# A fused attention and channel-mix layer on one core: another order at both ends, and the last half of a batch in quarters

## The chip, the cores and the metric

The kernel runs on one core of one Trainium2 chip. The metric is the device time in microseconds of one execution, the median of three runs. TensorE (PE) multiplies, VectorE (DVE) and GpSimd (POOL) work elementwise, ScalarE (ACT) evaluates functions, SyncE (SP) issues transfers; each engine takes its instructions strictly in order and waits on semaphores.

## What is computed

```python
x = L0_attn_x                      # (4, 1024, 128), fp32
x = x + layernorm(attn(layernorm(x)))
x = x + layernorm(ffn(layernorm(x)))

def attn(x):                       # 16 heads of 8 columns, one shared key and value head
    q = rope((x @ wq.T) in 16 heads);  k = rope(x @ wk);  v = x @ wv
    scores = q k^T / sqrt(8), causal
    return concat_heads(softmax(scores) @ v) @ wo.T

def ffn(x):                        # x_prev is x one token earlier
    xr = mu_r * x + (1 - mu_r) * x_prev;  xk = mu_k * x + (1 - mu_k) * x_prev
    return sigmoid(xr @ W_r.T) * (relu(xk @ W_k.T) ** 2 @ W_v.T)
```

## The kernel before

**Batches, groups, halves.** There are B = 4 batches of 1024 tokens. The 16 heads are worked in G = 4 groups of four, and in each group the queries in two halves of 512. For each group a first pass finds the maximum score of every query and head (`max`: a product on PE into a pair of banks `side_ps`, and one reduction on DVE, line 1286; 24 of them for a group, 8 for the first half). The maxima are split into bf16 parts on POOL (`m_split`), transposed on PE (`mT`), copied by ACT and moved by SP (`m_load`) beside the queries as further rows, so that the second pass gives scores with the maximum taken off. That pass is `unit` (line 997 on PE, exponential on ACT, line 1151, with a mask on POOL for blocks on the diagonal), and `pv` multiplies the exponentials with the values (line 1015) into one bank, `out_ps`. After a half of a group ACT copies this bank (`o_copy`, line 1158), and SP issues four transfers that move the four heads' rows from `o_out` to their place in `att` (line 951).

**Behind the attention**, each batch goes through a list of steps in pieces of tokens (`POST_KINDS`): `o_norm` (logarithm and exponential of the sums, lines 1165 and 1168), `o_mul` (829), the output product `y` (1117, copied in 1213), a layer norm, the residual `x1`, a second layer norm, the transpose `nT`, the token difference `diff`, `mix` (xr and xk), the gate `r`, `g_exp`, `g_ln`, `g_sum`, `g_out`, the squared branch `k` (product 1130, relu copy 1247) and `sq` (846), the product `f`, a layer norm and `out`. Pieces are two halves, and for the last batch 512, 256 and 256 tokens. For the last batch DVE does what POOL does otherwise.

**The order** isn't written by hand. `Planner` holds one queue of steps for each stream and takes from them by a model of costs and readiness; each engine's program is the resulting list walked in its order. Where PE would stand idle and `out_ps` isn't in use, the planner puts products of zeros in (`warm`, line 1062).

**The beginning**: both halves of batch 0 are loaded, normalised (823), transposed (1056) and projected to queries and keys (`qab`, 1102, and `kv`, 1069). The queries are turned and split in three bf16 parts (`q_split`: DVE lines 781, 785, 788, ACT 1255), the keys likewise on POOL (`k_split`, 803 to 810). The first group's queries are laid out by products (`q_sel`, 1090); the others go through DRAM (SP 901, 911).

Of the kernel before, what the change touches and what calls it, by code (L numbers as in the profile page):

```python
# [44 lines left out]
C_COLS = 1409  # L45
# [6 lines left out]
def main_units():  # L52

    out = []
    for qh in range(2):
        for kt in range(4 * (qh + 1)):
            width = HALF - P * max(0, kt - 4 * qh)
            if width <= HALF // 2:
                out += [(qh, kt, a, 0, 2, width) for a in range(2)]
            else:  # L60
                out += [(qh, kt, a, r, 1, width) for r in range(2) for a in range(2)]
    return out


UNITS = main_units()
# [14 lines left out]
DVE_JOBS = ("max", "qab", "kv", "f")  # L80
# [15 lines left out]

def place_in_set(i):

    at = 0
    while not first_of_set(i):  # L100
        i -= 1
        at += UNITS[i][4] * UNITS[i][5]
    return at


def heads_in_set(qh, kt):

    return [2 * r + un[2] for un in UNITS if un[:2] == (qh, kt) for r in range(un[3], un[3] + un[4])]


SECOND_HALF = min(i for i, un in enumerate(UNITS) if un[0] == 1)
# [9 lines left out]
def pv_parts(qh, kt):  # L121

    width = HALF - P * max(0, kt - 4 * qh)
# [3 lines left out]
def last_pv(b, g, qh):  # L127
    return ("pv", b, g, qh, 4 * qh + 3, pv_parts(qh, 4 * qh + 3)[-1])
# [6 lines left out]
def load_part(g):  # L135
# [3 lines left out]
POST_KINDS = ("o_norm", "o_mul", "y", "y_stats", "y_rstd", "y_norm", "x1", "x1_stats", "x1_rstd", "x1_norm",  # L139
              "nT", "diff", "mix", "r", "g_exp", "g_ln", "g_sum", "g_out", "k", "sq", "f", "f_stats", "f_rstd", "f_norm", "out")  # L140
PROJECTIONS = (("kv", ()), ("qab", (0,)), ("qab", (1,)))
MOVES = ("q_store", "q_load")
EITHER = ("x_norm", "o_mul", "y_norm", "x1", "x1_norm", "diff", "mix", "g_sum", "sq", "f_norm", "out")


def on_dve(e):

    return e[0] in EITHER and (e[1] == 0 if e[0] == "x_norm" else e[1] == B - 1)

# [5 lines left out]

def streams(b):

    pv = []
    for g in range(G):
        for qh in range(2):  # L160
            pv += [("pv", b, g, qh, kt, c) for kt in range(4 * qh + 4) for c in pv_parts(qh, kt)]
            pv.append(("o_copy", b, g, qh))
# [3 lines left out]
             + [("qab", b, 0), ("qab", b, 1), ("kv", b)] + [("prepare", 0)] * (b == 0),  # L166
# [5 lines left out]
        "max": [("max", b, g, i) for g in range(G) for i in range(len(MAX_JOBS))],  # L172
        "close": [e for g in range(G) for h in range(2) for e in
# [1357 lines left out]
```

## Time and profile before

| | us |
|---|---|
| median of 3 runs | 520.12 (519.93 to 526.24) |
| profiled execution, its own time | 518.27 |
| its span, first to last instruction | 516.5 |
| PE busy in it, of this products of zeros | 478.4, 33.7 |
| DVE, ACT, POOL busy | 411.8, 398.5, 284.5 |

The profile's time is 1.8 us over its span and 1.9 us under the median. Busy times of matmuls are modelled, so a PE shown busy isn't PE at its peak.

### The profile page before, as it was taken

What the parts mean: (1) busy time and instruction counts of PE and PEld (TensorE: products, weight loads), DVE (VectorE), ACT (ScalarE), POOL (GpSimd) and SP (SyncE); (2) the same over time, 40 slices, a digit from 0 to 9 for tenths busy, and PEclk for the clock granted to TensorE, in tenths of its full rate; (3) what the DMA queues carried; (4) which work ended last, traced back from release to release, by engine and by line L of the source; (5) the groups of instructions that cost most, each with busy time, mean ns of one, the idle gap of its engine ahead of it and who ended that gap; (6) DMA issues with size and microseconds to landing.
All of it is one profiled execution on the core that took longest, in us unless ns stands there. A gap on an engine that the chain in (4) does not pass through costs nothing.

```text
span 516.5 us, 13274 instructions
## 1 busy us (share of the span) xinstructions
PE 478.4 (93%) x5088; PEld 200.1 (39%) x5094; DVE 411.8 (80%) x755; ACT 398.5 (77%) x853; POOL 284.5 (55%) x462
## 2 busy tenths in 40 slices
PE   8779799999999999999999999999998999998884
PEld 3323333333334443443344343443343434433342
DVE  3679879998889898889888889898899898700586
ACT  2215268889898887989697999898989898889553
POOL 2325703145456888688647886757166977580200
PEclk9999759999999999999999999999999999999998
DMA  4192074110008302101157002010000010020001
GB/s 143 23 236 40 13 171 78 23 48 18 5 21 190 79 3 54 53 14 33 33 117 150 16 5 61 3 42 26 20 6 20 4 54 13 13 55 20 10 1 41
DMA packets 23311, 25.23 MB, mean 49 GB/s; under 512 B 3985, under 2 KB 16529, under 8 KB 23249
## 3 DMA queue, kind: packets, MB, share of 16 engines
q1 hardware_dynamic: 19552, 22.56, 18.8%
q10 hardware_dynamic: 3696, 1.84, 1.2%
q8 instruction: 40, 0.66, 0.6%
q14 instruction: 23, 0.18, 0.1%
HBM read 11.41 MB, written 8.39 MB: 38 GB/s over the span
## 4 chain that ended last, share of the span: by engine, by line
PE 69%; DVE 11%; ACT 8%; issue 6%; DMA 3%; POOL 1%; SPq 1%; POOLq 0%; ACTq 0%; DVEq 0%
PE out_ps L1015 27%; PE score_ps L997 16%; PE side_ps L1035 12%; DVE neg_part L1286 6%; ACT probs L1151 5%; PE score_ps L1117 3%; PE side_ps L1102 2%; ACT o_out L1158 1%; DMA xin<-x 1%; PE side_ps L1117 1%; PE side_ps L1040 1%; PE score_ps L1130 1%; DMA att<-o_out 1%; DVE neg_max L1286 1%; PE score_ps L1047 1%
## 5 line engine op out<-in xcount | busy, mean ns | idle before, releaser
L1151 ACT ACTIVATE probs<-score_ps 128x512 f32<-128x512 f32 (+2 forms) x640 | 315.7, 559 | 47.5 <-PE score_ps L997 42.7
L1286 DVE TENSOR_REDUCE neg_part<-side_ps 128x2 f32<-128x1024 f32 (+7 forms) x256 | 240.3, 985 | 28.2 <-PE side_ps L1035 25.6
L1015 PE MATMUL out_ps<-probs,v 128*32 128x256 f32 (+1 forms) x2560 | 184.5, 370 | 7.3 <-ACT o_out L1158 6.0
L997 PE MATMUL score_ps<-qs,k 51*128 51x512 bf16 (+2 forms) x640 | 141.3, 366 | 4.3 <-ACT probs L1151 3.5
L1035 PE MATMUL side_ps<-k,qs 48*128 48x512 bf16 (+7 forms) x768 | 129.7, 327 | 10.7 <-DVE neg_part L1286 5.7
L1382 POOL TENSOR_SCALAR_AFFINE_SELECT probs<-probs 128x512 f32<-128x512 f32 x128 | 80.5, 636 | 96.8 <-ACT probs L1151 90.0
L1286 DVE TENSOR_REDUCE neg_max<-side_ps 128x2 f32<-128x128 f32 (+7 forms) x128 | 91.7, 753 | 16.8 <-PE side_ps L1040 15.9
L997 PEld LDWEIGHTS score_ps<-qs,k 51*128 51x128 bf16 x640 | 42.3, 94 | 104.4 <-ACT probs L1151 72.4
L1015 PEld LDWEIGHTS out_ps<-probs,v 128*32 128x32 f32 x2560 | 54.2, 108 | 68.3 <-issue 42.9
L1035 PEld LDWEIGHTS side_ps<-k,qs 48*128 48x128 bf16 x768 | 38.8, 94 | 67.4 <-DVE neg_part L1286 29.6
L1040 PE MATMUL side_ps<-sel 64*128 64x64 bf16 x512 | 54.5, 193 | 0.0
L1062 PE MATMUL out_ps<-warm_src 128*128 128x512 bf16 x130 | 33.7, 405 | 2.6 <-POOL warm_src L1365 1.4
L1040 PEld LDWEIGHTS side_ps<-sel 64*128 64x128 bf16 x512 | 28.8, 97 | 10.0 <-issue 1.0
L1430 POOL TENSOR_TENSOR rstd<-var_eps,minus_half 128x4 f32<-128x4 f32 x24 | 25.0, 1044 | 2.0
L1158 ACT ACTIVATE o_out<-out_ps 128x512 f32<-128x512 f32 x32 | 19.4, 606 | 4.2 <-PE out_ps L1015 4.2
L829 DVE TENSOR_TENSOR recip<-att,recip 128x256 f32<-128x256 f32 (+1 forms) x3 | 1.4, 509 | 25.5 <-ACT recip L1168 25.5
L783 POOL CAST m_parts<-neg_max 128x16 bf16<-128x16 f32 x32 | 6.3, 196 | 27.3 <-DVE neg_max L1294 16.2
L1062 PEld LDWEIGHTS out_ps<-warm_src 128*128 128x128 bf16 x136 | 13.6, 104 | 18.9 <-issue 5.0
L1102 PE MATMUL side_ps<-xnT,w 128*64 128x512 f32 x64 | 15.1, 601 | 0.5 <-ACT xnT L1208 0.4
L1201 ACT ACTIVATE m_rows<-score_ps 48x128 bf16<-48x128 bf16 x32 | 8.5, 264 | 8.5 <-PE score_ps L1047 8.5
L1255 ACT ACTIVATE q_parts<-rot_a 128x512 bf16<-128x512 f32 x8 | 5.1, 634 | 12.7 <-DVE rot_a L781 6.5
L1315 DVE TENSOR_TENSOR rot_a<-side_ps,c 128x512 f32<-128x512 f32 x8 | 5.5, 692 | 10.8 <-PE side_ps L1102 10.8
(104 smaller groups left out, 460.8 us busy)
## 6 DMA issues: line engine op xcount, KB each, us to landing
qs<-q_rows_dram SPq DMA_DIRECT2D x16, 288.0 KB, 5.8
att<-o_out SPq DMA_DIRECT2D x128, 32.0 KB
q_rows_dram<-q_parts SPq DMA_DIRECT2D x8, 384.0 KB, 4.1
q_rows_dram<-q_parts SPq DMA_DIRECT2D x8, 256.0 KB, 4.6
xres<-x SPq DMA_DIRECT2D x4, 512.0 KB, 4.5
xin<-x ACTq DMA_DIRECT2D x7, 256.0 KB, 3.3
out<-xn SPq DMA_DIRECT2D x7, 256.0 KB, 2.3
qs<-q_rows_dram SPq DMA_DIRECT2D x12, 96.0 KB, 3.2
```

The source lines that it names most:

```text
L997: nc.tensor.matmul(take_slot(e, n * width), k[rows, b % 2, kt * P:(kt + 1) * P], queries(b, rows, g, qh, r, n, width), start=True, stop=True)\
L1015: last = nc.tensor.matmul(out_ps[32 * j:32 * j + VW, HALF - width + c0:HALF - width + c1], v[:, b % 2, kt, :], probs[:, set_of(end) % P_RI ...
L1035: last = nc.tensor.matmul(ps[:, a, 0:n], qs[rows, b % 2, g, h, at:at + 2 * QT], k[rows, b % 2, k0:k1], start=True, stop=not own_keys)
L1040: last = nc.tensor.matmul(ps[:, a, n - QT:n], row_sel[rows, :], key_mask[rows, :], start=False, stop=True)
L1062: nc.tensor.matmul(out_ps[:, :], warm_src[:, 0:P], warm_src[:, :], start=True, stop=True)
L1102: last = nc.tensor.matmul(ps[64 * h:64 * h + 64, n, :], w[:, col + 64 * r:col + 64 * r + 64], xnT[:, half_cols(h)], start=True, stop=True)
L1117: last = nc.tensor.matmul(ps[:, t * P:(t + 1) * P], src[:, cols(e)][:, t * P:(t + 1) * P], w[:, col:col + D], start=True, stop=True)
L1151: nc.scalar.activation(probs[:, set_of(e) % P_RING, at:at + n * width], slot_of(e, n * width), ACT.Exp, scale=SCALE).then_inc(slot_done, 1)
L1158: nc.scalar.activation(o_out[:, qh, :], out_ps[:, :], ACT.Copy).then_inc(o_copied, 1)
L1286: nc.vector.tensor_reduce(out=dst.rearrange("p (a t) -> p a t", a=2)[:, :, t % 8], in_=pair_of(e)[:, :, 0:k1 - k0], axis=mybir.AxisListTyp ...
L1382: nc.gpsimd.affine_select(out=d, in_=d, pattern=[[0, 4], [1, P]], compare_op=ALU.is_ge, fill=0.0, base=0, channel_multiplier=-1).then_inc( ...
L1430: nc.gpsimd.tensor_tensor(out=rstd[:, s, 0:n], in0=var_eps[:, s, 0:n], in1=minus_half[:, 0:n], op=ALU.pow).then_inc(ln_rstd[0], 1)
```

## The change

**At the end.** For the last batch `halves(b)` puts the streams in another order: groups 0 and 1 as before, then the first halves of groups 2 and 3, then their second halves. So the first 512 tokens are complete ahead of two second halves. The last half (group 3, second half) is split in two quarters (`BLOCKS` 2 and 3): the scores and products of its first 256 queries come first, then those of its last 256, both into `out_ps`. Its four heads aren't moved by SP: ACT copies a quarter (`o_part`), and two products with a constant (`C_PICK`) lay outputs and sums in 32 partitions of a pair of banks (`o_sel`), from which ACT takes logarithm and exponential and DVE the product. The other three groups' rows of such a piece are normalised ahead, from `att`, on 96 partitions.

**In the steps behind the attention** `mix` is two steps with a semaphore each (`mix_r`, `mix_k`), and `k` and `sq` stand behind `g_exp` instead of behind `g_out`. The last norm and sum of the last batch's first half go to POOL. The last batch's pieces are queued last first.

**At the beginning** keys are projected before queries, the products of `q_sel` wait part by part, batch 1 is loaded as soon as its buffer is free, and `after()` names steps that must stand ahead of others. `m_split` is one step of four instructions. The residual's load waits for the first group's second `m_load`. The products of zeros may go to a free bank of `score_ps` too, and their number is worked out with a slower clock up to 6.5 us.

**Planner constants**: `PV_SETS` 0 to 100, `AHEAD` of ACT 0 to 500 and of SP 1000 to 200, `NEAR` 50 to 100, which hold for the whole program. The same products and exponentials of data are made in all; only their cuts and order differ in the last half.

```diff
+BLOCKS = ((0, 4), (4, 8), (4, 6), (6, 8))
...
-UNITS = main_units()
+GROUP_UNITS = len(main_units((0, 1)))
+UNITS = main_units((0, 1)) + main_units((2, 3))
...
+LAST = (B - 1, G - 1, 1)
+LATE = 2
+
+def by_parts(b):
+    return range(1, len(pieces(b))) if b == B - 1 else range(0)
+
+def blocks_of(b, g, h):
+    return (2, 3) if (b, g, h) == LAST else (h,)
...
+POOL_LAST = (("f_norm", B - 1, 0), ("out", B - 1, 0))
...
+def halves(b):
+    late = LATE if b == B - 1 else G
+    return ([(g, h) for g in range(late) for h in range(2)] + [(g, h) for h in range(2) for g in range(late, G)])
...
-    for g in range(G):
-        for qh in range(2):
-            pv += [("pv", b, g, qh, kt, c) for kt in range(4 * qh + 4) for c in pv_parts(qh, kt)]
-            pv.append(("o_copy", b, g, qh))
+    for g, h in halves(b):
+        for q in blocks_of(b, g, h):
+            pv += [("pv", b, g, q, kt, c) for kt in range(BLOCKS[q][1]) for c in pv_parts(q, kt)]
+            pv.append(("o_copy", b, g, h) if q == h else ("o_part", b, q - 1))
...
-        "x_load": lambda: [("x_norm", b - 1, e[2])] + [("max", 0, 0, X1_AFTER)] * (b == 1),
+        "x_load": lambda: [("x_norm", b - 1, e[2])],
...
-        "xres_load": lambda: [("x1", b - 1, 1)] if b else [("q_load", 0, h, 1) for h in range(2)],
+        "xres_load": lambda: [("x1", b - 1, 1)] if b else [("m_load", 0, 0, 1)],
...
-DVE_LEAD, ACT_LEAD, PV_LEAD, PV_SETS, SMALL_LEAD = 1200, 1500, -500, 0, 0
+DVE_LEAD, ACT_LEAD, PV_LEAD, PV_SETS, SMALL_LEAD, LATE_LEAD = 1200, 1500, -500, 100, 0, 0
-AHEAD = {"act": 0, "dve": 0, "pool": 1000, "sp": 1000}
+AHEAD = {"act": 500, "dve": 0, "pool": 1000, "sp": 200}
-NEAR, FEED, PV_RANK, SMALL_RANK = 50, 500, 0, 350
-X_GATE, X1_AFTER = -2, 0
+NEAR, FEED, PV_RANK, SMALL_RANK = 100, 500, 0, 350
+X_GATE, X1_AFTER, STATS1_AFTER = -2, 16, 23
...
+                elif kind == "o_sel":
+                    ps = take_pair(e)
+                    pe.wait_ge(part_copied, upto("o_part", ("o_part",) + e[1:]))
+                    for i in range(2):
+                        last = nc.tensor.matmul(ps[P - 32:P, i, 0:count(e) * P],
+                                                c[:, C_PICK + 32 * i:C_PICK + 32 * (i + 1)],
+                                                o_out[:, 1, in_half(e)], start=True, stop=True)
+                    last.then_inc(pair_ready, 1)
```

**Where it moves instructions.** First PE's row at the very beginning, up to the first products of the maximum pass (`score_ps<-c,xn` are the transposes, `side_ps<-xnT,w` the queries, `side_ps<-w,xnT` keys and values, `score_ps<-q_parts,sel` is `q_sel`). Before:

```order
L1062 MATMUL out_ps<-warm_src 128x512 x31
L1056 MATMUL score_ps<-c,xn 128x128 x8
L1062 MATMUL out_ps<-warm_src 128x512 x2
L1102 MATMUL side_ps<-xnT,w 64x512 x8
L1069 MATMUL side_ps<-w,xnT 128x40 x8
L1062 MATMUL out_ps<-warm_src 128x512 x14
L1080 MATMUL score_ps<-sel,k_parts 128x128 x8
L1090 MATMUL score_ps<-q_parts,sel 128x512 x9
L1035 MATMUL side_ps<-k,qs 128x64 x2
```

The same place after the change:

```order
L1162 MATMUL out_ps<-warm_src 128x512 x16
L1152 MATMUL score_ps<-c,xn 128x128 x8
L1162 MATMUL out_ps<-warm_src 128x512 x2
L1171 MATMUL side_ps<-w,xnT 128x40 x8
L1204 MATMUL side_ps<-xnT,w 64x512 x8
L1162 MATMUL out_ps<-warm_src 128x512 x6
L1182 MATMUL score_ps<-sel,k_parts 128x128 x8
L1162 MATMUL out_ps<-warm_src 128x512 x15
L1192 MATMUL score_ps<-q_parts,sel 128x512 x6
L1131 MATMUL side_ps<-k,qs 128x64 x2
```

Fifteen products of zeros ahead of the transposes are gone, keys stand before queries, and three of the nine `q_sel` products that stood ahead of the first maximum product stand behind it.

DVE's row in the same place, from the last split of the queries on (`neg_max` and `neg_part` are reductions of the maximum pass, `stats` the norm of batch 1, `rot_` and `krot_` the projections). Before:

```order
L788 TENSOR_TENSOR q_parts<-rot_b,q_parts 128x8x64 x2
L1286 TENSOR_REDUCE neg_max<-side_ps 128x2 x8
L1269 BN_STATS stats<-xin 128x6 x4
L1273 BN_AGGR mv<-stats 128x2 x4
L1269 BN_STATS stats<-xin 128x6 x4
L1273 BN_AGGR mv<-stats 128x2 x4
L1286 TENSOR_REDUCE neg_part<-side_ps 128x2 x15
L1315 TENSOR_TENSOR rot_a<-side_ps,c 128x512
```

After the change:

```order
L876 TENSOR_TENSOR q_parts<-rot_b,q_parts 128x8x64 x2
L1397 BN_STATS stats<-xin 128x6 x4
L1401 BN_AGGR mv<-stats 128x2 x4
L1414 TENSOR_REDUCE neg_max<-side_ps 128x2 x8
L1414 TENSOR_REDUCE neg_part<-side_ps 128x2 x16
L1397 BN_STATS stats<-xin 128x6 x4
L1401 BN_AGGR mv<-stats 128x2 x4
L1414 TENSOR_REDUCE neg_max<-side_ps 128x2
L1422 TENSOR_TENSOR neg_max<-neg_part 128x16
```

The 24 reductions of the first group now stand in one row, with no projection of batch 1 between them.

PE's row at the end, from the last products of data with `v` on (`w,recip` is `y`, `w,xr` is `r`, `shift,w` is `k`, `o_out,c` is `o_sel`). Before:

```order
L1015 MATMUL out_ps<-probs,v 32x128 x4
L1062 MATMUL out_ps<-warm_src 128x512 x15
L1124 MATMUL score_ps<-c,xn 128x128 x4
L1062 MATMUL out_ps<-warm_src 128x512 x13
L1117 MATMUL score_ps<-w,xr 128x128 x4
L1117 MATMUL score_ps<-w,recip 128x128 x4
L1130 MATMUL score_ps<-shift,w 128x512
L1062 MATMUL out_ps<-warm_src 128x512 x15
L1117 MATMUL side_ps<-w,k_relu 128x128 x4
```

After the change:

```order
L1111 MATMUL out_ps<-probs,v 32x128 x4
L1162 MATMUL out_ps<-warm_src 128x512
L1211 MATMUL side_ps<-o_out,c 32x256 x2
L1162 MATMUL out_ps<-warm_src 128x512 x5
L1229 MATMUL score_ps<-w,recip 128x128 x2
L1162 MATMUL out_ps<-warm_src 128x512 x7
L1236 MATMUL score_ps<-c,xn 128x128 x2
L1162 MATMUL out_ps<-warm_src 128x512 x8
L1229 MATMUL score_ps<-w,xr 128x128 x2
```

What follows the last product with `v` was all of the first half's channel mix and both quarter pieces; now it is the last quarter piece and the rest of the one before it.

## Rows read from the trace of the kernel before

**Rows 1.** Stretches of the span: length, busy us and instructions by engine, granted clock, DMA.
```profile
0.00:40.70 40.70, 32.97 (x178) 14.47 (x181) 23.34 (x66) 9.43 (x18) 12.23 (x27) 0.96 0.54 137
40.70:67.50 26.80, 22.38 (x194) 9.58 (x192) 23.79 (x33) 10.86 (x23) 15.41 (x26) 0.83 0.10 22
67.50:75.50 8.00, 7.66 (x52) 2.19 (x52) 5.64 (x7) 5.24 (x11) 0.00 (x0) 0.51 0.79 190
75.50:445.60 370.10, 358.29 (x4162) 147.46 (x4162) 328.06 (x534) 324.87 (x690) 239.37 (x384) 1.00 0.19 43
445.60:483.80 38.20, 33.99 (x398) 13.41 (x397) 7.60 (x33) 33.24 (x72) 17.52 (x26) 1.00 0.12 30
483.80:516.50 32.70, 23.11 (x117) 12.95 (x120) 23.34 (x86) 14.82 (x44) 0.00 (x0) 0.93 0.08 21
```

**Rows 2.** The same stretches, products of zeros alone (line 1062): PE, weight loads, clock, DMA.
```profile
0.00:40.70 40.70, 19.12 (x67) 7.18 (x70) 0.96 0.54 137
...
483.80:516.50 32.70, 14.58 (x63) 6.38 (x66) 0.93 0.08 21
```

**Rows 3.** Timeline of the beginning: start, us, engine, line, operation, idle before and releaser.
```profile
1.40 9.65 PE L1062 MATMUL out_ps<-warm_src 128*128 128x512 bf16 x31 [1.40 <-POOL warm_src L1365]
...
6.57 2.11 DVE L823 TENSOR_SCALAR xn<-xin,mv,rstd 128x128 f32<-128x128 f32 x8
...
12.75 3.65 PE L1102 MATMUL side_ps<-xnT,w 128*64 128x512 f32 x16 [0.40 <-ACT xnT L1208]
...
16.34 1.98 PE L1069 MATMUL side_ps<-w,xnT 128*128 128x40 f32 x16
...
17.72 0.68 DVE L781 TENSOR_TENSOR rot_a<-rot_a,rot_b 128x512 f32<-128x512 f32 x1
...
19.59 1.92 DVE L785 TENSOR_TENSOR rot_b<-rot_a,q_parts 128x512 f32<-128x512 f32 x2
...
21.43 1.83 DVE L788 TENSOR_TENSOR q_parts<-rot_b,q_parts 128x512 bf16<-128x512 f32 x2
...
27.52 0.62 DVE L1286 TENSOR_REDUCE neg_max<-side_ps 128x2 f32<-128x128 f32 x2 [4.26 <-PE side_ps L1040]
...
35.96 0.87 DVE L1269 BATCH_NORM_STATS2 stats<-xin 128x6 f32<-128x128 f32 x4 [1.53 <-DMA xin<-x]
```

**Rows 4.** The page's groups, maximum pass on DVE: count | busy us, mean ns | idle before.
```profile
L1286 DVE TENSOR_REDUCE neg_part<-side_ps 128x2 f32<-128x1024 f32 (+7 forms) x256 | 240.3, 985 | 28.2 <-PE side_ps L1035 25.6
...
L1286 DVE TENSOR_REDUCE neg_max<-side_ps 128x2 f32<-128x128 f32 (+7 forms) x128 | 91.7, 753 | 16.8 <-PE side_ps L1040 15.9
```

**Rows 5.** Timeline: the first group's maxima are joined, moved, and used by the second half's units.
```profile
57.78 0.31 DVE L1294 TENSOR_TENSOR neg_max<-neg_part 128x16 f32<-128x16 f32 x1
...
63.62 1.51 SPq L943 DMA_DIRECT2D qs<-m_rows  x2
...
67.54 0.62 PE L997 MATMUL score_ps<-qs,k 51*128 51x512 bf16 x2
```

**Rows 6.** Timeline of the end, from the last copy of `out_ps` to the last instruction.
```profile
483.77 0.60 ACT L1158 ACTIVATE o_out<-out_ps 128x512 f32<-128x512 f32 x1 [1.39 <-PE out_ps L1015]
...
488.85 0.42 ACT L1165 ACTIVATE recip<-att 128x256 f32<-128x256 f32 x1
...
493.36 0.67 ACT L1213 ACTIVATE y<-score_ps 128x256 f32<-128x256 f32 x2
...
505.43 1.03 PE L1130 MATMUL score_ps<-shift,w 128*128 128x256 f32 x4
...
513.80 0.43 DVE L850 TENSOR_TENSOR xn<-ff,x 128x256 f32<-128x256 f32 x1
```

**Rows 7.** The chain that ended last, two of its pieces: start, us, what.
```profile
494.03 0.52 ACT gate_abs L1232
...
501.35 0.79 DVE stats L1269 x4
```

More of the change, by code:

```diff
@@ L284, in needs @@
         "g_out": lambda: [("g_sum",) + own, ("f",) + before],
-        "k": lambda: [("mix",) + own, ("f",) + before],
+        "k": lambda: [("mix_k",) + own, ("f",) + before],
         "sq": lambda: [("k",) + own],
@@ L384, in ready @@
             t = max(t, self.done[n])
+        if any(n not in self.done for n in after(e)):
+            return None
         if e[0].endswith("_stats") and len(self.stats) >= LN_SLOTS:
@@ L432, in take @@
                 self.slots += 1
-            if e[0] == "o_copy" and engine == "act":
+            if e[0] in ("o_copy", "o_part") and engine == "act":
                 self.out_free = t
@@ L470, in order @@
                         heads.append((max(t, now), n))
-            assert heads, [q[0] for q in queues.values() if q]
+            if not heads:
+                others = [(max(self.ready(q[0]), self.free[steps(q[0])[0][0]]), rank, q)
+                          for rank, q in enumerate(queues.values())
+                          if q and gate(q[0]) <= self.units and self.ready(q[0]) is not None]
+                e = min(others, key=lambda x: x[:2])[2].pop(0)
+                self.take(e)
+                out.append(e)
+                continue
             e = queues[self.choose(heads, queues)].pop(0)
-            if self.idle_bank():
-                n = int((self.ready(e) - self.free["pe"] - WARM_GAP) // WARM)
-                if n > 0 and steps(e)[0][0] == "pe":
-                    out.append(("warm", self.n_warm, n))
+            if steps(e)[0][0] == "pe":
+                warm = self.warm(self.ready(e) - self.free["pe"])
+                if warm:
+                    out.append(warm)
                     self.n_warm += 1
-                    self.take(out[-1])
+                    self.take(warm)
             self.take(e)
@@ L481, in order, with warm @@
         return out
-    def idle_bank(self):
-        return not self.set_free or ("o_copy", B - 1, G - 1, 1) in self.done
+    def warm(self, gap):
+        own_bank = not self.set_free or ("o_part", B - 1, len(LAST_PIECES) - 1) in self.done
+        if not own_bank and (self.slots < S_RING or self.slot_free[self.slots % S_RING] > self.free["pe"] - SLOT_GAP):
+            return None
+        n, time = 0, 0.0
+        while True:
+            one = WARM if self.free["pe"] + time > COLD_END else 2 * WARM
+            if time + one > gap - (WARM_GAP if own_bank else SLOT_GAP):
+                return ("warm", self.n_warm, n, time, -1 if own_bank else self.slots) if n else None
+            n, time = n + 1, time + one
     def choose(self, heads, queues):
@@ L704, in upto, with m_split_upto @@
             return each * (plan.n[kind, e] + 1)
+        def m_split_upto(half, step):
+            return 4 * plan.n["m_split", ("m_split",) + half] + step
         def upto_either(e):
@@ L1376, in do @@
                     _, b, g, i = e
-                    qh, kt, width = UNITS[i][0], UNITS[i][1], UNITS[i][5]
-                    if kt < 4 * qh or not last_of_set(i):
+                    width = UNITS[i][5]
+                    if not (on_diagonal(i) and last_of_set(i)):
                         return
```

319 lines of the change are left out of this document (193 added, 126 removed).

## The prediction, made before the changed kernel ran

> **What bounds the kernel now.** I read the span in stretches first, to see which engine is full where [rows 1]. From 75.5 to 445.6 us PE is busy 358.29 of 370.1, DVE 328.06, ACT 324.87: PE is the bound there, with 11.8 us idle in all. At 445.6 the maximum pass is over, DVE has next to nothing to do, and PE (33.99) and ACT (33.24 of 38.20) share the bound until the last product with `v` at 483.8. The last 32.7 us are a chain: of PE's 23.11 busy us 14.58 are products of zeros [rows 1, 2]. The first 40.7 us are the other thin place: 32.97 busy, of it 19.12 zeros, so 13.85 us of useful work. Then the timelines, to see what the chains at both ends are made of. At the start thirty-one products of zeros hold PE until 11.05, though the normalised input is ready at 6.57 + 2.11 = 8.68; the first reduction of the maximum pass comes at 27.52 [rows 3]; the first group's maxima are joined at 57.78 and used at 67.54 [rows 5]. From 67.5 to 75.5 the granted clock is 0.51, the lower level (1.2 GHz), after a stretch at 0.83 in which PE was busy 22.38 of 26.8 us [rows 1]. At the end, 5.1 us pass from the start of the last copy of `out_ps` (483.77) to the first use of what SP moved (488.85), and the last addition ends at 514.23, 2.3 us ahead of the span's end [rows 6].
>
> **The beginning.** Sixteen of the thirty-one products of zeros by their mean take 5.0 of the 9.65 us [rows 3]; the first may be slower ones, so PE is free between 6.4 and 8.7, ahead of the last input, and the projections start near 10.0 instead of 12.75. Keys first cost 1.98 us on the way [rows 3], so the queries' projection ends at 10.0 + 1.98 + 3.65 = 15.7 against 16.40 before, and its DVE steps and the splits, 7.0 us from there to 23.26 before, bring q_parts to about 22.0 (the keys' three DVE steps no longer stand among them). Gain here 1.3 us. From q_parts to the first reduction 4.26 us pass before [rows 3], in which the keys' transposes and seven to nine of `q_sel`'s products stand; the transposes are now done while the splits run, and two thirds of the first `q_sel` products too. Bounds: no less than a product, a copy and a maximum product (1.5 us), no more than 4.26; I take 1.8. First reduction at 23.8, 3.7 us earlier. The norm statistics of batch 1 ahead of it (1.25 us on DVE) lie in this wait.
>
> The reductions of one group take (240.3 + 91.7) / 16 = 20.75 us [rows 4]. Before, 30.3 us lie between the first one and the join: a stall for batch 1's input (its statistics come at 35.96) and its projections on PE and DVE [rows 3, 5]. Now they stand in one row, so the join comes at 23.8 + 20.75 + 1.25 (statistics) + 1.2 of gaps = 47.0, and the second half's units, which waited 9.76 us for the split, the transpose and SP before [rows 5], some 8.8 us behind it (POOL has a norm of batch 1 ahead of the split), at 55.8 against 67.54. That is 11.7 us, but not all is won: by then PE has not done batch 1's projections (5.6 us by [rows 3]), its keys' transposes (1.0) and four reductions' products (1.8), which follow while PE is the bound. Left: 11.7 − 8.4 = **3.3 us**.
>
> The clock: 7.66 busy us between 67.5 and 75.5 are done at half rate [rows 1] and would take 3.8. The changed program has thirteen products of zeros in free `score_ps` banks where the stretch before this one had none. If PE keeps 2.4 GHz, 3.8 us come back, less 0.7 for such products standing in the way of ready work: **3.1**. If not, 0 or a little below. I take the first, since the first 40.7 us with their 19.12 of zeros are at 0.96. Beginning together: −6.4 (−2.5 to −8).
>
> A rule of the Trainium skill bears on the splits. In the trace two DVE steps that run beside POOL's split of the keys take 1.92 us, while one of the same width without it takes 0.68 [rows 3]. The page GPSIMD Engine Reference, section Specifications, says that GpSimd shares its SBUF interfaces with VectorE and contends when the DVE instruction has two SBUF inputs. By that rule, with which the rows agree so far, keys first would end POOL's work before these steps and the first reduction would come 4 × 0.28 = 1.1 us sooner still; the two kinds of step differ in data type too, so I leave the sum as it is.
>
> **The middle** gets other planner constants. They change the order among ready steps, not the work. Bounds: all 11.8 idle us can't go; I take 0, ±3.
>
> **Before the last product with `v`.** Two things are put ahead of it. (a) The order of halves leaves 52 units behind the last maximum product instead of 62, and 132 products with `v` instead of 164: 42 products more for PE inside its bound stretch, at 33.99 / 398 = 0.085 us each, **+3.6** (2.5 to 4). (b) Behind the pass, ACT loses ten exponentials and gains the first half's remaining eight copies and functions and the first quarter's and the other groups' logarithms: 79 instructions for 72, at 33.24 / 72 = 0.46 us 3.2 us more, of which the shorter ones (96 and 32 partitions wide, 256 long) take less; I count 2.4. ACT has 5.0 us of idle time there [rows 1] and PE 4.2, spread over waits for each other, which this work partly fills: **+1** (0 to 3). What hides it is that idle time; without it the full 3 us would show. POOL, idle at the end of before, takes the first half's last norm and sum, off the path.
>
> **After it.** 32.7 us before. The SP move is replaced: copy 0.4, two `o_sel` products, logarithm and exponential, a DVE product. The nearest row for `o_sel` is the fp32 product with 256 columns, 1.03 us for two [rows 6]. Then `y` and its copy: in all 1.1 + 0.9 + 0.5 + 0.6 + 0.5 with the first copy's 0.6 is 4.2 us to the end of y's copy, against 494.03 − 483.8 = 10.2 before. From there before takes 20.2 us to 514.23 [rows 6] with two quarters side by side and the first half's mix among them. The first half's own steps stand on that chain with 0.52 us of `gate_abs` and 0.79 of `stats` [rows 7] and, with its other gate steps and square, about 3.3; the doubled steps of the second quarter cost about 2, and `k` beside the gate takes the relu copy, the square and the product, 1.2 us between them, off it, against 0.3 added to the gate. I take 14.8 + 1.4 for what the quarter before still mixes in (its DVE steps stand between), so 16.2. Last, 2.3 to the end. Sum 4.2 + 16.2 + 2.3 = 22.7, so **−10.0** (−7.5 to −11.4).
>
> The Trainium skill's page DMA: Bandwidth & Descriptors, section "Anatomy of one DMA — SWDGE (gpsimd) path", gives a fixed part of about 2.0 us for a DMA. By it alone, taking the four moves away would save 2 us, and the end would be 2.5 us less good; the trace has 5.1 for copy, four issues and landing [rows 6], and it decides.
>
> **Sum.** −6.4 + 0 + 3.6 + 1 − 10.0 = −11.8 us. The profiled execution of 518.27 goes to 506.5, its span of 516.5 to 504.7; the median is 1.85 above that execution, so 520.12 becomes **508.3**.
>
> **Rivals.** *Given back* (chance 0.27): the clock falls all the same and the end of the main part is limited by ACT in full. Then the beginning gives −3, (b) costs 3, and the last chain, with both quarters on one DVE, 24.5: −3 + 3.6 + 3 − 8.2 = −4.6, 515.5. For it: ACT is busy 33.24 of 38.2 already [rows 1]. Against: the filler products. *More* (0.15): PE's idle time in the middle shrinks by 3 because the maximum pass leads by more, and (b) hides: 503.5. *Slower* (0.05): the new constants pull products with `v` ahead of ready scores. Each then holds PE's queue, with all score and maximum products behind it, until an exponential or a mask is done, and DVE and ACT wait for those. It decides from 0.74 us per group on: 16 groups × 0.74 = 11.8, that is when the idle time of the 370 us doubles; at 1 us it is 524.3. Against: the cuts and tile shapes in steady state are as before. *No effect at the start* (inside the first rival): tables or weights land too late for the earlier projections; the first reduction then stays near 27 and 3.7 us of the 6.4 go.
>
> **How the numbers follow.** The forecast (0.53) covers 505.5 to 512. Range 503 to 516: it takes in the better case from 503 and nearly all of the first rival. A change under 2% (10.4 us, here 509.7) is about what a measurement of this kernel can't tell from none. Of the forecast's 0.53 some 0.40 lies under 509.7, with the better case's 0.15 that is 0.55 for faster; 0.42 within; 0.03 slower, over half of the slower case.
>
> **What would show it.** First reduction near 23.8, join near 47, second half's units near 56, full clock between 55 and 76; the maximum pass ending near 442.8 (−6.4 + 3.6); last product with `v` near 482; 22.7 us behind it. It would be wrong if PE idled much more than 12 us in the middle, if the last stretch came out at 25 or more, or if the clock fell in another place.

## The result: 0.7 per cent, where 2.3 were forecast

The changed kernel takes **518.02 us** (median of 20 executions, 515.25 to 523.61) against 521.89 for the kernel before on the same chips (20 executions). The ratio is 0.9931, with a 95% interval of 0.9909 to 0.9954: a gain, but outside the forecast range of 503 to 516. Here and below a ratio and its interval leave out executions more than 1.5% above the fastest of the same kernel. The profiled execution took 516.81 us, its span is 515.0 at a mean granted clock of 0.964; the one of before had 518.27, 516.5 and 0.976.

Both ends came out close to the forecast. First the beginning, to be read against [rows 3] and [rows 5]. Columns: start, us, engine, line, what, count, idle before and releaser.

```profile
1.40 6.56 PE L1162 MATMUL out_ps<-warm_src 128*128 128x512 bf16 x16 [1.40 <-POOL warm_src L1500]
...
10.68 1.95 PE L1171 MATMUL side_ps<-w,xnT 128*128 128x40 f32 x16 [0.35 <-ACT xnT L1336]
12.56 3.65 PE L1204 MATMUL side_ps<-xnT,w 128*64 128x512 f32 x16
...
18.80 1.47 DVE L873 TENSOR_TENSOR rot_b<-rot_a,q_parts 128x512 f32<-128x512 f32 x2
20.58 0.69 DVE L876 TENSOR_TENSOR q_parts<-rot_b,q_parts 128x512 bf16<-128x512 f32 x1 [0.31 <-ACT q_parts L1383]
21.59 0.69 DVE L876 TENSOR_TENSOR q_parts<-rot_b,q_parts 128x512 bf16<-128x512 f32 x1 [0.31 <-ACT q_parts L1383]
...
23.77 1.86 DVE L1414 TENSOR_REDUCE neg_max<-side_ps 128x2 f32<-128x128 f32 x4 [0.29 <-PE side_ps L1136]
...
48.74 0.17 DVE L1422 TENSOR_TENSOR neg_max<-neg_part 128x16 f32<-128x16 f32 x1
```

First reduction 23.77 (forecast 23.8, before 27.52), join (the first group's maxima put together) 48.74 (forecast 47.0, before 57.78), second half's units at 57.62 (forecast 55.8). Then the end, against [rows 6].

```profile
493.67 0.38 ACT L1287 ACTIVATE o_out<-out_ps 128x256 f32<-128x256 f32 x1 [1.25 <-PE out_ps L1111]
...
494.43 1.05 PE L1211 MATMUL side_ps<-o_out,c 128*32 128x256 f32 x4
...
495.58 0.38 ACT L1293 ACTIVATE recip<-side_ps 32x256 f32<-32x256 f32 x1 [0.61 <-PE side_ps L1211]
...
496.43 0.43 DVE L1464 TENSOR_TENSOR recip<-side_ps,recip 32x256 f32<-32x256 f32 x1 [1.73 <-ACT recip L1296]
...
497.68 0.38 ACT L1341 ACTIVATE y<-score_ps 128x256 f32<-128x256 f32 x1 [1.28 <-PE score_ps L1229]
```

From the last product with `v` (493.6) to the copy's end 4.5 us (forecast 4.2), to the end of the span 21.4 (forecast 22.7, before 32.7).

What lies between did not. These are stretches cut at the join, the end of the last reduction and the last product with `v`: length, then busy us of PE, PEld, DVE, ACT, POOL, clock, DMA share and GB/s. First before, then the changed kernel.

```profile
57.78:445.60 387.82, 372.97 (x4262) 152.37 (x4262) 342.44 (x553) 332.79 (x705) 246.71 (x401) 0.98 0.20 45
445.60:483.70 38.10, 33.99 (x398) 13.41 (x397) 7.50 (x33) 33.20 (x71) 17.52 (x26) 1.00 0.12 30
```
```profile
0.00:48.70 48.70, 43.59 (x268) 16.99 (x271) 34.84 (x78) 15.26 (x31) 10.20 (x27) 0.89 0.42 108
48.70:452.70 404.00, 386.97 (x4383) 159.21 (x4385) 348.02 (x560) 338.53 (x718) 259.23 (x413) 0.97 0.20 46
452.70:493.60 40.90, 35.98 (x351) 15.11 (x350) 17.40 (x64) 35.55 (x80) 15.18 (x23) 0.96 0.08 21
493.60:515.00 21.40, 13.19 (x65) 6.83 (x65) 13.43 (x53) 9.10 (x30) 3.34 (x3) 0.94 0.09 25
```

From join to last product with `v` it is 425.9 us before and 444.9 after; forecast were 482 − 47 = 435.0. Finer stretches of the changed kernel show where.

```profile
75.50:112.80 37.30, 34.55 (x422) 13.03 (x421) 32.98 (x54) 28.97 (x64) 21.12 (x37) 1.00 0.26 67
112.80:120.20 7.40, 7.20 (x56) 2.13 (x48) 4.24 (x5) 5.32 (x11) 2.61 (x3) 0.54 0.46 124
...
160.60:167.40 6.80, 6.80 (x52) 2.79 (x53) 4.16 (x15) 2.89 (x8) 5.52 (x11) 0.53 0.10 24
167.40:226.70 59.30, 53.67 (x580) 21.16 (x580) 48.81 (x80) 47.75 (x102) 41.61 (x62) 0.99 0.38 80
226.70:233.40 6.70, 6.66 (x50) 2.48 (x52) 4.96 (x20) 4.23 (x8) 5.50 (x7) 0.56 0.06 15
233.40:445.60 212.20, 207.91 (x2452) 87.52 (x2448) 185.78 (x300) 190.25 (x405) 151.40 (x234) 1.00 0.16 38
```

The clock is at its lower level three times, where [rows 1] had 1.00 from 75.5 to 445.6. Twice PE stood still just before, for the maxima's rows (`m_rows`). In the kernel before, PE has no such wait between 75 and 450 us; what it waits for most there, with the longest single wait at the end:

```profile
PE out_ps L1015 <- ACT o_out L1158: 4.0, 8, 0.7
```

The wait at 222 us in the changed kernel, seen on PE, on SP, and on ACT, which copies the awaited maxima:

```profile
221.55 0.64 PE L1111 MATMUL out_ps<-probs,v 128*32 128x256 f32 x8
226.71 0.61 PE L1090 MATMUL score_ps<-qs,k 51*128 51x512 bf16 x2 [4.52 <-DMA qs<-m_rows]
```
```profile
203.27 6.27 SPq L990 DMA_DIRECT2D q_rows_dram<-q_parts  x6
209.65 3.24 SPq L1040 DMA_DIRECT2D att<-o_out  x4
213.00 3.67 SPq L1000 DMA_DIRECT2D qs<-q_rows_dram  x8
216.72 4.55 SPq L1032 DMA_DIRECT2D qs<-m_rows  x4
```
```profile
212.99 0.26 ACT L1329 ACTIVATE m_rows<-score_ps 48x128 bf16<-48x128 bf16 x1
...
217.52 0.73 SPq L1032 DMA_DIRECT2D qs<-m_rows  x1
```

SP issues eight loads of batch 2's queries (four of 288 KB, four of 96) and right behind them four transfers of maxima, 6 KB each: two for the second half of the group that PE is working on, then two for the group after it. PE's unit waits for the first two only. Their rows are ready at 213.25 (212.99 + 0.26), SP comes to them at 216.72, 3.5 us later, and has issued both at 218.25 (217.52 + 0.73); PE goes on at 226.71, 8.5 us after that, with the DMA engines busy all the while (share 1.05 or more in each us from 216 to 224). Batch 2's queries are first used at the start of its maximum pass, 16 maximum jobs further on in the order; the 6 KB are wanted at once.

```profile
101.70 7.19 SPq L990 DMA_DIRECT2D q_rows_dram<-q_parts  x6
108.94 1.63 SPq L1032 DMA_DIRECT2D qs<-m_rows  x2
```

The first stop is alike: the maxima, ready at 103.25, are behind batch 1's stores and leave at 108.94, and PE stands still for 1.96 us until 111.93.

### The profile page after: what moved, and what is told of

It reads as the page before. It is cut to its first block, busy times and chain, and to the rows that moved or that the text cites. A ratio compares the mean times of both kernels' runs of the same rounds, so it can differ in the third digit from the quotient of the medians.

```text
span 515.0 us, 13248 instructions
## 1 busy us (share of the span) xinstructions
PE 479.7 (93%) x5063; PEld 198.1 (38%) x5070; DVE 413.7 (80%) x752; ACT 398.4 (77%) x858; POOL 288.0 (56%) x465
## 4 chain that ended last, share of the span: by engine, by line
PE 69%; DVE 11%; ACT 9%; issue 6%; DMA 3%; POOL 2%; SPq 0%; ACTq 0%; DVEq 0%; POOLq 0%
PE out_ps L1111 26%; PE score_ps L1090 16%; PE side_ps L1131 11%; ACT probs L1263 6%; DVE neg_part L1414 5%; PE score_ps L1229 3%; PE side_ps L1204 3%; DMA qs<-m_rows 2%; PE score_ps L1242 1%; PE side_ps L1136 1%; PE side_ps L1229 1%; PE side_ps L1171 1%; ACT o_out L1270 1%; PE out_ps L1162 1%; DVE stats L1397 1%
## 5 line engine op out<-in xcount | busy, mean ns | idle before, releaser
L1111 PE MATMUL out_ps<-probs,v 128*32 128x256 f32 (+1 forms) x2560 | 186.6, 374 | 5.1 <-ACT o_out L1270 4.3
L1131 PE MATMUL side_ps<-k,qs 48*128 48x512 bf16 (+7 forms) x768 | 132.7, 328 | 5.7 <-DVE neg_part L1414 2.3
L1162 PE MATMUL out_ps<-warm_src 128*128 128x512 bf16 x85 | 25.7, 439 | 2.5 <-POOL warm_src L1500 1.4
L918 POOL TENSOR_TENSOR recip<-att,recip 128x512 f32<-128x512 f32 x6 | 7.6, 1272 | 15.0 <-ACT recip L1281 15.0
L1397 DVE BATCH_NORM_STATS2 stats<-xin 128x6 f32<-128x128 f32 x32 | 6.9, 278 | 9.4 <-DMA xin<-x 9.4
L1162 PEld LDWEIGHTS out_ps<-warm_src 128*128 128x128 bf16 x88 | 8.9, 109 | 14.0 <-issue 6.5
L1401 DVE BATCH_NORM_AGGREGATE mv<-stats 128x2 f32<-128x6 f32 x128 | 12.5, 158 | 1.2
L891 POOL TENSOR_TENSOR krot_a<-krot_a,krot_b 128x128 f32<-128x128 f32 x4 | 1.8, 454 | 20.8 <-DVE v L1459 20.8
```

The lines of the kernel that those rows point to most:

```text
L1111: last = nc.tensor.matmul(out_ps[32 * j:32 * j + VW, at + c0:at + c1], v[:, b % 2, kt, :], probs[:, set_of(end) % P_RING, n * width + c0:n ...
L1131: last = nc.tensor.matmul(ps[:, a, 0:n], qs[rows, b % 2, g, h, at:at + 2 * QT], k[rows, b % 2, k0:k1], start=True, stop=not own_keys)
L1162: nc.tensor.matmul(bank, warm_src[:, 0:P], warm_src[:, :], start=True, stop=True)
```

## The experiments

**Was it the planner's numbers, keys first, or the order of halves?**

e1: `PV_SETS 0`, `AHEAD` act 0 and sp 1000, `NEAR 50`, as before the change.

> The changed kernel with the planner's four numbers put back (PV_SETS 0, AHEAD act 0 and sp 1000, NEAR 50); keys first stay for every batch. Theory A (keys first for every batch push the queries' moves on SP into the loads of maxima that units wait for): the moves stay late, so at least one of the two waits for qs<-m_rows stays, 515 to 519 us. Theory B (the new numbers cost what is missing in the middle): the waits and the half-rate stretches between 110 and 232 us go, 508 to 511 us. Theory C (the clock would have fallen somewhere in any order): about 517 us, half-rate stretches at other places.

0.9925 (0.9884 to 0.9965), 519.69 us, profiled at 0.973. Both long waits on `m_rows` are gone (1.6 us in all remain between 75 and 450 us), the time is the same: theory B's 508 to 511 is out. Between the join and the last product with `v`, half rate costs 5.1 us in this trace, for 11.9 in the changed kernel's, but PE is idle for 25.3, for 21.9, and its work is 411.9 us, for 408.9 (the terms are those of the table further down).

e2: projections in the old order in batches 1 to 3.
```
-    return [("kv", b), ("qab", b, 0), ("qab", b, 1)]
+    return [("kv", b), ("qab", b, 0), ("qab", b, 1)] if b == 0 else [("qab", b, 0), ("qab", b, 1), ("kv", b)]
```


> The changed kernel with the order of projections put back for batches 1 to 3 (queries, then keys); batch 0 keeps its keys first. Theory A: q_load of batches 1 to 3 leaves 14 to 60 maximum jobs earlier, no wait of a unit for qs<-m_rows, the half-rate stretches behind them go too: 6.5 us of waits and 3 to 9 us of clock, 507 to 511 us. Theory B: nothing of the kind, 516 to 519 us. Theory C: the waits go, the clock falls elsewhere, 512 to 514 us.

1.0051 (1.0018 to 1.0085). e3 is e1 and e2 together.

> The changed kernel with both put back: the planner's four numbers, and queries before keys in batches 1 to 3. Theory A: as e2, 507 to 511 us. Theory B: 508 to 511 us and e2 clearly above it. Theory C: 512 to 514 us.

1.0116 (1.0066 to 1.0166). Theory A falls as I had put it: earlier queries do not help. In e2 one wait for `m_rows` stays (2.1 us), in e3 there are two (5.5 us), though the queries' moves leave earlier. The plan is drawn anew from the first projections of batch 1 on in e2, and from its 50th step on in e1 and e3; that other things collide there is likely, but I have not followed it up.

e4: `LATE = G`, the plain order of halves.

> The changed kernel with the last batch's order of halves as before (first half, second half of each group: LATE = G); quarters of the last half and products of zeros as in the change. By the prediction's term (a) for the end, the order of halves costs 3.6 us of PE work ahead of the end of the maximum pass and 1 us of ACT, and gives the first half's own steps (about 4 to 6 us) cover in the last chain: this kernel ends its pass 3.6 us sooner and has a longer last chain, net +1 to +4 us against the changed kernel, 519 to 522 us. Rival: the cover is worth nothing, since ACT is the bound there, -1 to 0 us, 517 to 518.

0.9977 (0.9943 to 1.0011), 522.23 us. The last product with `v` ends at 494.25, as in the changed kernel (493.6, and 495.2 in its second trace), and the chain behind it takes 27.2 us in place of 21.4. So the order of halves gives some 5.8 us behind the last product in these traces, and 0.5% (2.4 us) by the ratios. e4's plan is the changed kernel's for its first 1538 of 1902 steps (344 of the 384 maximum jobs), so up to there the two differ only as two executions do. The maximum pass ends 6.1 us later in its trace (458.8 against 452.7), not 3.6 us sooner; half rate takes 3.4 us more up to there. And its plan leaves 52 units behind the last maximum product, as many as the changed kernel's, where e6 below, with the new order of halves, leaves 60: the ten units of the prediction's term (a) are not the order of halves' doing.

**Other rivals.** e5 holds the moves back inside the plan, so that the planner orders all that follows anew.
```
+            ("q_store", 1, 0): [("m_load", 0, 2, 1)], ("q_store", 1, 1): [("m_load", 0, 2, 1)],
+            ("q_load", 2, 0, 0): [("m_load", 1, 2, 1)], ("q_load", 2, 0, 1): [("m_load", 1, 3, 0)],
+            ("q_load", 2, 1, 0): [("m_load", 1, 2, 1)], ("q_load", 2, 1, 1): [("m_load", 1, 3, 0)]
```


> The changed kernel, but SP gets the queries' stores of batch 1 behind the load of the second half's maxima of group 2, and the queries' loads of batch 2 behind the loads of maxima of groups 2 and 3 that units wait for; what follows is planned anew. Theory A2 (PE's stops at 110 and 222 us, 2.0 and 4.5 us, come from the maxima's rows standing behind the queries' moves on SP, and each stop is followed by 6.8 us at half rate, 3.4 us of work): both stops and both half-rate stretches go, 6.5 + 6.8 = 13.3 us less at most; 505 to 510 us. Theory C2 (what is freed there comes back as another stop, since all the same moves must be made within the same batch): a stop on q_load or on the maxima at another place, 514 to 519 us.

0.9960 (0.9927 to 0.9992). Both stops are gone and the mean clock of its executions is 0.972 in place of 0.963, and yet nothing is gained. I first took this as the end of the theory of the stops. It was the other way round, as e9 shows: the new plan had brought losses of its own. In its trace, again between join and last product with `v`, half rate costs 3.4 us for 11.9, but the work is 415.2 us for 408.9 and zeros 3.8 for 2.2.

e6: the new end with the old beginning and the old numbers. The three lines that matter:
```
-    return [("kv", b), ("qab", b, 0), ("qab", b, 1)]
+    return [("qab", b, 0), ("qab", b, 1), ("kv", b)]
...
-COLD_END, PE_START = 6500, 1400
+COLD_END, PE_START = 0, 0
```


> The new end alone: the changed kernel with the old beginning (queries before keys in all batches, no steps held back, no products of zeros in score banks, batch 1's input and projections early) and the planner's four old numbers. If the end is worth what the prediction gave it (-10.0 + 4.6 = -5.4 us): ratio 0.990, about 517.5 us. If the end is worth its full 10 us, 513 us, and then the new beginning gives nothing or costs. If the new end is worth nothing by itself, 521 to 523 us and the 0.7 percent are the beginning's.

1.0042 (1.0009 to 1.0074): slower than before, although its last chain takes 23.1 us. Its trace has 441.4 us between join and last product with `v`, for 425.9 before: idle 24.1 for 19.0, half rate 15.2 for 8.5, work 402.1 for 398.5.

e7: no products of zeros in `score_ps`.

> The changed kernel without the thirteen products of zeros in free score banks; nothing else in the order changes. If they are what keeps the clock up in the first 75 us: more half-rate time there (10 us more, 5 us of work), 521 to 524 us. Rival: PE stands still around them in any case and they only stand in the way, 516 to 519 us.

0.9926 (0.9889 to 0.9964). Over all twelve executions the median is 521.13 against 523.0 (0.9964), and the mean clock 0.948, lower than that of any other kernel here. So these products (thirteen in the beginning, three more in the middle; all sixteen are gone) do hold the clock up; what they give is about 2 us in the medians of all executions (0.9964 against 518.02 / 521.89 = 0.9926), within the spread of 515 to 530, and nothing by the ratios.

e8: batch 1's input and projections not held back.

> The changed kernel with batch 1's input, statistics, transposes and projections no longer held back until the first group's maxima are joined: they come after 8 maximum jobs instead of 43, and the queries' moves of batch 1 leave after 20 to 29 jobs instead of 78 to 85. If holding them back is what the beginning gains by: the join later than 48.7 us by 5 to 8 us, 520 to 523 us. If holding them back costs more in the middle (stop at 110 us, half rate behind it) than it gives: 511 to 515 us.

1.0018 (0.9982 to 1.0054). First reduction 30.11, join 58.61: holding batch 1 back is what brings the join forward. Its waits on `m_rows` are longer too, 9.7 us in all for 6.7, so not all of the 0.9% against the changed kernel is the join's.

e10: the new beginning with the old end (`LATE = G`, no quarters, heads moved by SP).

> The new beginning alone: the changed kernel with the old end (halves in plain order, the last half in one piece, its heads moved by SP); the planner's new numbers and the squared branch beside the gate stay. The end's chain is then 28 to 33 us in place of 21.4. If the two parts add up (new end alone measured 1.0042, both 0.9931): this one below 0.9931, which can't be with a longer end. If the parts don't add up because each order of steps meets other stops and another clock in the middle: 519 to 526 us, ratio 0.995 to 1.008.

1.0101 (1.0053 to 1.0149); the last chain takes 37.1 us. Next to 0.9931, the new end is worth 1.7% (8.9 us) on the new beginning; by the medians of all executions, 525.80 / 523.40 = 1.0046 next to 0.9926, it is 1.2%. This is a clean comparison: like e4, e10 keeps the changed kernel's plan for 1538 steps. By e6 the new beginning is worth 1.1% on the new end, though e6 has the old numbers too. Each part gains in its place, and each alone is slower than the kernel before. For e10 the reason is in its trace: it has the changed kernel's middle with both of its stops (1.8 and 4.6 us) and the long chain behind. e6 has a middle of its own, as have e1, e2, e3, e5 and e8: an edit at the beginning or to the planner's numbers draws the rest anew.

**The stops by themselves.** e9 lets the planner run and then moves entries of SP alone, so that every other engine keeps the changed kernel's order.
```
+    for moved, behind in (([("q_store", 1, h) for h in range(2)], ("m_load", 0, 2, 1)),
+                          ([("q_load", 2, h, part) for h in range(2) for part in range(2)], ("m_load", 1, 2, 1))):
+        out = [e for e in out if e not in moved]
+        n = out.index(behind) + 1
+        out[n:n] = moved
```


> The changed kernel with only SP's order touched: every other engine's order is the changed kernel's own. SP gets the stores of batch 1's queries behind the load of the second half's maxima of group 2, and the loads of batch 2's queries behind those of the second half of group 2, which were 2.0 and 4.5 us late before. Theory A3 (the two stops cost their length and the half-rate stretches behind them): PE's stops at 110 and 222 us are gone or under 1 us, mean clock up by 0.01 or more, 511 to 514 us, ratio 0.98 to 0.985. Theory C3 (PE only loses there what another engine loses later anyway, and the planner's new order in e5 was not what ate the gain): ratio 0.990 to 0.996.

**0.9736** (0.9686 to 0.9787), 508.07 us (median of 6): faster than both kernels by more than either forecast of it. SP and the stretches:

```profile
211.25 1.52 SPq L1038 DMA_DIRECT2D qs<-m_rows  x2
212.88 3.74 SPq L1006 DMA_DIRECT2D qs<-q_rows_dram  x8
```
```profile
52.10:444.30 392.20, 381.56 (x4386) 157.63 (x4386) 347.96 (x560) 338.60 (x719) 259.63 (x413) 1.00 0.21 47
444.30:484.20 39.90, 35.12 (x352) 14.94 (x350) 17.34 (x63) 35.38 (x80) 15.17 (x23) 1.00 0.08 22
```

The maxima leave 5.5 us earlier, the queries' loads at the same time as before (213). No wait on `m_rows` is left on PE between 75 and 450 us, and after 69 us the clock doesn't fall until the last two us. (One of 2.4 us stands at 37 us, in the beginning, where the changed kernel's first trace has 0.2 and its second 1.5.) This is e9's execution with the highest clock, 0.982; the mean of its six is 0.972.

e13 and e14 move one set each.

> The changed kernel, SP's order alone, and only one set moved: the loads of batch 2's queries behind the load of the second half's maxima of group 2. If each stop costs by itself: this one takes the stop of 4.5 us at 222 us and the half-rate stretch behind it, 4.5 + 3.4 = 7.9 us at most, ratio 0.978 to 0.984. If the gain of e9 is from the first move and what follows it: 0.990 to 0.994.

> The changed kernel, SP's order alone, and only the stores of batch 1's queries moved behind the load of the second half's maxima of group 2. If each stop costs by itself: the stop of 2.0 us at 110 us and the half-rate stretch behind it go, 2.0 + 3.4 = 5.4 us at most, ratio 0.982 to 0.990. If only the second stop matters: 0.991 to 0.994.

e13: 0.9782 (0.9735 to 0.9828), 512.43 us; e14: 0.9838 (0.9794 to 0.9882), 514.42 us. Either set gives part of it, and each ratio lies in the range forecast for the case that each stop costs by itself. The intervals overlap, so I don't rank the two.

e15 leaves both waits in place and puts 8 and 18 products of zeros ahead of the two waiting units.
```
+    for index, unit, zeros in ((9001, ("unit", 0, 2, SECOND_HALF[0]), 8), (9002, ("unit", 1, 2, SECOND_HALF[0]), 18)):
+        n = out.index(unit)
+        slots = sum(e[0] in ACT_JOBS for e in out[:n])
+        out.insert(n, ("warm", index, zeros, 0.0, slots))
```


> The changed kernel with 8 and 18 products of zeros put into a score bank just ahead of the two units that wait (1.7 and 3.9 us of them); both waits stay. If the clock falls because PE stands still there: no half-rate stretch at 112 and 225 us, 3.4 us of work each come back, up to 6.8 us less what the products stand in the way: ratio 0.981 to 0.989. If it falls for another reason, or the products only delay: 0.993 to 0.998.

0.9781 (0.9736 to 0.9826), mean clock of its executions 0.979, the highest here; over all six executions the median is 512.40 against 522.14 (0.9813). On PE, and the stretches around both stops:

```profile
219.82 4.06 PE L1167 MATMUL score_ps<-warm_src 128*128 128x512 bf16 x18
224.12 0.39 PE L1095 MATMUL score_ps<-qs,k 51*128 51x512 bf16 x2 [0.23 <-DMA qs<-m_rows]
```
```profile
112.50:120.50 8.00, 7.40 (x72) 2.82 (x70) 5.57 (x7) 5.45 (x11) 5.39 (x7) 1.00 0.36 91
...
160.60:167.40 6.80, 6.80 (x65) 2.98 (x64) 4.56 (x16) 4.55 (x11) 5.79 (x13) 1.00 0.10 24
...
224.00:233.40 9.40, 8.93 (x104) 3.44 (x104) 8.69 (x20) 8.37 (x17) 8.76 (x11) 1.00 0.07 15
```

(This is the trace of one of its longer executions, with a span of 513.9.) The unit still waits for the same rows; only PE doesn't stand still meanwhile, and the clock stays at its higher level in both places. 26 products without any use are worth 1.5% (1.1% over all executions). How much of this is the clock no trace shows: in this one it is down at 51 to 59 and 280 to 288 us instead, and half rate costs 10.2 us in the middle, for 11.9.

For the longer stop the falling clock is shown to follow from PE standing still. Seven traces have a stop of 4.2 to 5.0 us near 225 us (both of the changed kernel, e4, e7, e8, e10 and e14), and in all seven the clock falls there; of the ten traces without it only e1's has a fall at that place. For the stop of some 2 us it is not: the clock falls behind it in three traces (the changed kernel's first, e2, e13) and not in four (its second, e4, e7, e10). The page TensorE: Matmul & The Clock Gate of the Trainium skill, section "HAM oscillation — how this bites in real kernels", ties a clock that falls again and again to waits for DMA; for the longer stop the traces agree.

**The same instructions once more.** e11 and e12 are second traces of the two kernels.

> The changed kernel once more, unchanged, for a second trace of the same instructions. If the order alone decides where the clock falls: half-rate stretches at 24 to 36, 112 to 120, 160 to 168, 225 to 234 us again. If it differs from one execution to the next: other stretches or lengths, and a span that differs by 0.32 us for each us at half rate.

> The kernel before once more, for a second trace of it. The prediction took its stretch from 75.5 to 511 us, at full clock in the first trace (mean clock 0.976), for its usual state. Its other executions have a mean clock of 0.965, some 12 us more at half rate: one to three stretches of 3.4 or 6.8 us in the middle or at the start are to be seen here. If the first trace was typical: none in the middle.

Stretches of e11, then of e12:

```profile
40.70:57.60 16.90, 15.33 (x130) 4.90 (x129) 14.86 (x25) 5.20 (x12) 9.60 (x16) 0.83 0.04 9
57.60:75.50 17.90, 16.09 (x151) 6.47 (x150) 14.95 (x21) 12.12 (x24) 4.05 (x11) 0.90 0.11 32
...
110.00:125.00 15.00, 12.48 (x145) 5.36 (x144) 12.35 (x28) 11.67 (x25) 8.69 (x12) 1.00 0.60 141
...
225.00:235.00 10.00, 6.85 (x52) 2.49 (x52) 5.48 (x21) 4.24 (x9) 6.93 (x10) 0.66 0.21 35
```
```profile
155.00:175.00 20.00, 19.15 (x217) 8.80 (x213) 17.32 (x34) 15.50 (x35) 15.08 (x27) 0.92 0.81 168
```

518.39 and 522.38 us. Where the clock falls differs from one execution to the next: e11 has it down at 39 to 47 and 63 to 68 us, where the first trace had 1.00, and its shorter stop (at 114 us) isn't followed by a fall this time, while the longer one is. The kernel before has two falls in its middle this time (172 and 400 us), 3.4 us at half rate each, as expected.

## Why the prediction was wrong, step by step

**The beginning's work** held for the first reduction: 23.8 and 23.77. The join, forecast at 47.0, came at 48.74; but in the eight traces that share this beginning (the changed kernel's two, e4, e9, e10, e13, e14, e15) it lies between 48.5 and 52.1, so the first trace was on the lucky side and the forecast up to 5 us early. Of the first part, the four DVE steps beside POOL's split took 1.92 + 1.83 = 3.75 us before [rows 3] and 1.47 + 0.69 + 0.69 = 2.85 now, when POOL's split is over (at 16.6). That is 0.9 us, against the 1.1 that the prediction worked out by the rule of the Trainium skill (GPSIMD Engine Reference, Specifications) and left out of its sum: the trace agrees with the rule.

**"The clock: 3.1"** failed. The first trace did keep 2.4 GHz between 40.7 and 75.5 us, as forecast, but e11, of the same instructions, did not. And it fell where I had counted nothing at all. Besides, I priced before's stretch from 67.5 to 75.5 alone; 40.7 to 67.5 at 0.83 in [rows 1] was another 9.1 us at half rate.

**"The middle: 0, ±3"** failed, and it is the step that decides. From join to last product with `v`, in us of PE's time, each from the stretches shown (idle is length less busy; half the time at the lower level, which I read in slices of 1.5 us; zeros are line 1162's):

| | before | changed | e9 |
|---|---|---|---|
| length | 425.9 | 444.9 | 432.1 |
| idle | 19.0 | 21.9 | 15.4 |
| half of the time at half rate | 8.5 | 11.9 | 1.7 |
| products of zeros | 0 | 2.2 | 3.0 |
| the rest, work | 398.5 | 408.9 | 412.0 |

Work was forecast to rise by 8.4 + 3.6 = 12.0, and rose by 10.4. The forecast difference was 9.1 and the measured one 19.0. The missing 9.9 is: half rate +3.4 where −3.8 was forecast (7.2), idle +3.0 where 0 was (3.0), zeros 2.2 for 0.7 (1.5), less 1.6 of work, 10.1 in all. In the bound, "±3 of 11.8 idle us", I had allowed for small waits to move about; two waits of 2.0 and 4.5 us in one place each weren't in it, and the sum has no term for SP's queue, although the change cut SP's look-ahead and put the queries' projections last. The order of SP's entries alone shows eight loads of queries ahead of four of maxima; only the trace shows that a unit wants the first two of these at once.

In e9, against the changed kernel, idle is 6.5 us less and the half-rate loss 10.2 less; 3.1 come back as work and 0.8 as zeros: 12.8. Of this 9.3 show in the span, since e9's beginning and end take 3.5 us longer in this trace (52.1 + 21.5 for 48.7 + 21.4), and part of the clock's share is the luck of an execution at 0.982.

**Term (a)** was about right in size and wrong in its reason: of the 10.4 us of work 10.1 lie ahead of the end of the pass, and 52 units do stand behind it, but e4 has the same 52 with the plain order of halves. Behind the pass PE has 351 products for 398 and isn't less busy for it (35.98 us for 33.99, 1.7 of it half rate), since the first half's channel mix stands there now. The stretch behind the pass grew by 2.8 us (38.1 to 40.9) where (b) said 1; 1.7 of it is half rate.

**The rivals.** "Given back" named 515.5, near the result, with other reasons: not ACT in the last stretch (35.55 busy of 40.9, before 33.20 of 38.1) and not a longer last chain (21.4, forecast 22.7). "Slower" named the new numbers and products with `v` ahead of scores: e1 shows that putting the numbers back changes nothing in the time, though the two long stops go with them, and the stop was on SP.

**The end** held: −11.3 behind the last product, forecast −10.0. The 14.8 in its sum doesn't come out of its own terms, which give 20.2 − 3.3 − 2 − 1.2 + 0.3 = 14.0; with it the forecast would have been −10.8. In the same way *More* is 508.3 − 3 − 1 = 504.3, not 503.5. The fixed 2.0 us of a DMA stand in the Trainium skill (DMA: Bandwidth & Descriptors, "Anatomy of one DMA — SWDGE (gpsimd) path") for the gpsimd path, and SP issued the four moves. No run here shows the figure, and the sum made no use of it.

**The base.** The 518.27 us of before were one of its better executions: over 89 executions its mean clock is 0.965 and its mean time 522.7. Among the 20 executions of the changed kernel, time falls by 3.2 us for each 0.01 of clock (a fitted line), which is 10.3 us at half rate; so a us at half rate costs about 0.3 us, not the 0.5 that a kernel bound by PE alone would pay. The two kernels' mean clocks are alike (0.965 and 0.963), so that part of the difference between the first two traces isn't the change.

**What stays open.** Why the clock falls at 160 us, with PE at 6.80 of 6.80 busy, in both traces of the changed kernel (and 1 to 10 us later in e4, e7, e8 and e10) and not in e9, e13, e14 and e15; why e6, with 0.4 us of such waits, is slower than before, beyond what its one trace shows; and why work varies by some us between orders (408.9 and 412.0) with the same instructions. For the last, part may be how rows read: score products of 512 columns last 0.38 us in a row of their own but follow each other faster, so short waits between them don't show as idle. The Trainium skill, Perfetto Trace Analysis, section "Tensor Engine Instruction (MATMUL, LD_WEIGHTS)", says too that the ends of products are modelled.

## What to carry to other kernels

When a planner sets the order, an edit at the beginning or to its numbers redraws the middle (e1, e2, e5, e6, e8), while an edit at the end left the first 1538 of 1902 steps as they were (e4, e10): before trusting a sum of local gains, look in each queue for a small transfer that is wanted at once behind large ones that are wanted later, and mend that on the one queue, with the rest of the order held still (e9 against e5: 0.9736 and 0.9960 for the same idea). A stop of PE can cost more than its length, because the clock may fall behind it, as it did each time behind the one of 4.2 to 5.0 us; if it can't be taken away, fill it. And take the base from several executions: a profile with a mean clock 0.01 above the usual one is 3 us of luck.

## What the hardware showed that I had not expected

- In a kernel that is otherwise over 95% busy in its middle, PE's clock fell behind every stop of 4.2 to 5.0 us near 225 us (seven traces) and behind three of seven of some 2 us near 115 us, and stayed down for some 7 us. With the stops of 2.0 and 4.5 us filled, the mean clock of all executions goes from 0.963 to 0.979 and the ratio from 0.9931 to 0.9781.
- The same instructions have the clock down in different places in different executions (0.948 to 0.970 in the 20 of the changed kernel, 513.5 to 521.8 us of span), and the time goes with it.
- Two transfers of 6 KB, issued by 218.25 us behind eight of 96 and 288 KB, let PE go on only 8.5 us later. The DMA share is 1.05 or more in each us from 216 to 224, 0.91 in the next, and 0.10 from 225 to 227.
